# A convolution, attention and step-scan kernel: shift by multiply and add, scores by fours, other orders at the seams

## The diff under test

The shift on GpSimd is written as a multiplication by -1 or 1 and an addition of the row value (kept negated in the unmasked case, and now the exponential takes no scale of -1); scores are issued for four samples at once, with eight shifted buffers; the masked output of group 3 stands ahead of the inverses of groups 0 and 1; the groups' centring, variance and scale matmuls change order; in a step with attention and feed-forward ScalarE takes all four first hidden strips; and TensorE gets matmuls whose result is not used (`spare`) at three places of that step's end.

```diff
-        NSH = 6
+        NSH = 8
...
-        LATTF = LPRE + ATTY[:NG - 1] + "ADAD" + ATTY[-1] + "AA" + "ADAD" + "AD"
+        LATTF = LPRE + ATTY[:NG - 1] + "AAAA" + ATTY[-1] + "AA" + "ADAD" + "AD"
...
-                    last = nc.gpsimd.tensor_scalar(sh[b % NSH][:, ih, :], sh[b % NSH][:, ih, :], nmax[:, b, ih:ih + 1], 1.0,
-                                                   ALU.subtract if masked else ALU.add, ALU.mult)
+                    last = nc.gpsimd.tensor_scalar(sh[b % NSH][:, ih, :], sh[b % NSH][:, ih, :], -1.0 if masked else 1.0,
+                                                   nmax[:, b, ih:ih + 1], ALU.mult, ALU.add)
...
-            for n in range(B // 2):
-                if n + 2 < B // 2:
-                    wait(pe, s_nm if masked else s_cp, base, 2 * n + 2 - (0 if masked else B))
-                    scores_pe(pe, (2 * n + 4, 2 * n + 5), keys)
-                turn_pe(pe, base, 2 * n)
-                if n % 2 == 0 and n:
-                    weigh_pe(pe, base, t, k0, n // 2 - 1)
-                turn_pe(pe, base, 2 * n + 1)
+            for g in range(NG):
+                if g + 1 < NG:
+                    wait(pe, s_nm if masked else s_cp, base, GB * (g + 1) - (0 if masked else B))
+                    scores_pe(pe, range(GB * (g + 1), GB * (g + 2)), keys)
+                for q in range(GB):
+                    turn_pe(pe, base, GB * g + q)
+                    if q == 1 and g:
+                        weigh_pe(pe, base, t, k0, g - 1)
...
             centred(2)
+            variance(2)
+            centred(3)
             scale(0)
             scale(1)
-            variance(2)
-            centred(3)
+            variance(3)
             scale(2)
-            variance(3)
             spare(bank[1], 4)
             scale(3)
...
                     outputs(t, k, (0, 1))
+                    spare(bank[5], 6)
                     t.drained(pe, k)
                     hidden(r, 1)
+                    spare(bank[3], 4)
                     next_step(pe, b, reg_r, reg_op, reg_code)
                     t.drained(pe, k + 2 + GB)
                     outputs(t, k + 2 + GB, (2, 3))
                     weight_products()
+                    spare(bank[6], 4)
...
-                nc.scalar.activation(flat(probT[b]), bank[4 + b % 2][:, :], ACT.Exp, scale=-1.0 if masked else 1.0).then_inc(s_P, 1)
+                nc.scalar.activation(flat(probT[b]), bank[4 + b % 2][:, :], ACT.Exp).then_inc(s_P, 1)
...
-                    hidden(t, K_HF, 0)
+                    hidden(t, K_HF, 0, range(GB))
...
-                    if b in (10, 14):
-                        output((b - 10) // GB)
+                    if b % GB == 3 and b >= 2 * GB:
+                        output(b // GB - 2)
...
+            masked_output(3)
             inverted(0)
             inverted(1)
-            masked_output(3)
             inverted(2)
...
                     t = Tasks(LATTF, dve.snap(reg_task), dve.snap(reg_da), dve.snap(reg_dd))
-                    hidden(t, K_HF, 0)
                     pick_op(r)
```

More of the change, by code:

```diff
@@ L1096, in token0, with hidden @@
                     act.reg_alu(reg_ffns, reg_ffns, 1, ALU.add)
-                def hidden(t, k, gp):
-                    for q in (0, 2):
+                def hidden(t, k, gp, strips=(0, 2)):
+                    for q in strips:
                         t.filled(act, k + q)
```

## The program it belongs to

```python
x = x + conv51(gn(x), weight[:, IDX] + kpe)          # 16 x 32 x 16 x 16, depthwise
t = tokens(x)                                        # 16 samples, 256 tokens, 32 channels
t = t + attn(ln(t))                                  # one masked attention, mask from a spike scan
t = t + steps(ln(t))                                 # 33 steps, most of them skipped
# attn:  scores = where(mask, Q K^T * scale, -inf); w = softmax(scores); out = (w V) Wo + bo
# step:  op = argmax(h[0, 0, :19]); y = softmax(q k^T) v wo[op] if am[op]
#        z = relu(h w1[op] + b1[op]) w2[op] + b2[op]   if fm[op]
return from_tokens(t)
```

## The kernel as it stood

| | us |
|---|---|
| median of 3 runs (lowest, highest) | 211.02 (210.61, 212.21) |
| the profiled execution | 209.71 |
| its span in the profile | 207.6 |
| busy PE / DVE / ACT / POOL | 170.0 / 115.3 / 90.4 / 83.9 |

### Profiler output for the unedited kernel

One profiled execution on the slowest core, in us unless ns is written; L12 is line 12 of the kernel. 1 busy time (PEld: TensorE's weight loads), 2 busy tenths in 40 slices (PEclk: granted clock), 3 DMA queues, 4 the chain that ended last, 5 costly groups with the idle time before them and its releaser, 6 DMA issues.

```text
span 207.6 us, 4356 instructions
## 1 busy us (share of the span) xinstructions
PE 170.0 (82%) x1443; PEld 103.9 (50%) x1447; DVE 115.3 (56%) x265; ACT 90.4 (44%) x179; POOL 83.9 (40%) x157
## 2 busy tenths in 40 slices
PE   8999978795296999497599888999885789998932
PEld 6878742354153455244454355766542467666410
DVE  2435689399665217604742626546975054487772
ACT  2555404175023213215313635966553167665530
POOL 2930000008079999994220007656300065655000
PEclk9999999999559679759955799999999589999995
DMA  6800000000000000000100000000000000000003
GB/s 169 285 3 0 3 1 2 0 3 3 0 0 2 3 0 0 0 3 0 24 0 3 6 19 3 0 0 3 2 3 24 2 0 0 0 0 0 0 0 104
DMA packets 3019, 3.48 MB, mean 17 GB/s; under 512 B 505, under 2 KB 2361, under 8 KB 3002
## 3 DMA queue, kind: packets, MB, share of 16 engines
q1 hardware_dynamic: 2858, 3.00, 4.8%
q10 hardware_dynamic: 144, 0.25, 0.4%
HBM read 2.73 MB, written 0.53 MB: 16 GB/s over the span
## 4 chain that ended last, share of the span: by engine, by line
PE 47%; DVE 19%; POOL 18%; issue 8%; ACT 5%; DVEq 1%; ACTq 0%; POOLq 0%
POOL shifted L453 17%; PE bank L550 8%; PE bank L568 7%; PE bank L636 5%; DVE mem L1279 4%; PE bank L582 3%; PE bank L834 3%; PE bank L588 3%; PE bank L654 3%; PE bank L533 2%; ACT shifted L950 2%; PE bank L841 2%; DVE big L1447 2%; PE bank L621 2%; DVE sinv L1326 2%
## 5 line engine op out<-in xcount | busy, mean ns | idle before, releaser
L453 POOL TENSOR_SCALAR shifted<-shifted,nmax 128x256 f32<-128x256 f32 x96 | 65.5, 701 | 43.6 <-DVE nmax L1321 36.8
L963 ACT ACTIVATE big<-bank 128x512 f32<-128x512 f32 x48 | 28.1, 599 | 38.7 <-PE bank L568 38.7
L568 PE MATMUL bank<-ident,shifted 128*128 128x128 f32 x192 | 30.2, 293 | 7.7 <-POOL shifted L453 6.2
L1321 DVE TENSOR_REDUCE nmax<-shifted 128x2 f32<-128x512 f32 x32 | 21.5, 683 | 23.3 <-ACT shifted L950 23.0
L568 PEld LDWEIGHTS bank<-ident,shifted 128*128 128x128 f32 x192 | 21.3, 146 | 20.7 <-POOL shifted L453 13.5
L950 ACT ACTIVATE shifted<-bank 128x512 f32<-128x512 f32 x32 | 19.2, 600 | 8.7 <-PE bank L550 8.7
L1326 DVE RECIPROCAL sinv<-bank 128x256 f32<-128x256 f32 x12 | 20.9, 1745 | 0.5 <-PE bank L588 0.5
L1317 DVE CUSTOM_DVE_ANT_0 shifted<-bank,negm 128x256 f32<-128x256 f32 x32 | 11.6, 420 | 13.6 <-PE bank L550 13.6
L550 PE MATMUL bank<-hT,qT 32*128 32x256 f32 x128 | 16.8, 434 | 0.0
L582 PE MATMUL bank<-big,v 128*32 128x256 f32 x192 | 14.6, 426 | 0.7 <-ACT big L963 0.7
L588 PE MATMUL bank<-big,onesc 128*32 128x256 f32 x192 | 14.3, 420 | 0.0
(11 more groups left out here) (170 smaller groups left out, 235.9 us busy)
## 6 DMA issues: line engine op xcount, KB each, us to landing
xrev<-xrev_dram SPq DMA_DIRECT2D x1, 512.0 KB, 4.9
xin<-xtok_dram SPq DMA_DIRECT2D x1, 512.0 KB, 5.3
out_dram<-outT SPq DMA_DIRECT2D x2, 256.0 KB, 2.7
maskc<-maskc_dram SPq DMA_DIRECT2D x1, 256.0 KB, 5.3
kx<-kx_dram ACTq DMA_DIRECT2D x1, 248.0 KB, 3.0
wf<-wf_dram SPq DMA_DIRECT2D x3, 81.0 KB, 1.9
wx<-wx_dram SPq DMA_DIRECT2D x1, 216.0 KB, 3.4
constf<-constf_dram SPq DMA_DIRECT2D x1, 186.0 KB, 4.9
```

Of the source, the lines that this page charges most:

```text
L453: last = nc.gpsimd.tensor_scalar(sh[b % NSH][:, ih, :], sh[b % NSH][:, ih, :], nmax[:, b, ih:ih + 1], 1.0, ALU.subtract if masked else ALU ...
L568: mm = pe.transpose(bank[4 + b % 2][:, jh * S + ih * P:jh * S + (ih + 1) * P], sh[b % NSH][:, ih, jh * P:(jh + 1) * P], ident)
L963: nc.scalar.activation(flat(probT[b]), bank[4 + b % 2][:, :], ACT.Exp, scale=-1.0 if masked else 1.0).then_inc(s_P, 1)
L1321: m = nc.vector.tensor_reduce(nmax[:, b, :], sh[b % NSH][:, :, :], AX.X, ALU.max, negate=True)
```

## Forecast, written ahead of the run

The prediction took GpSimd's slow subtract shifts to bound the masked attention. Gains of 14.5, 4, 2, 0.8 and 1.2 us summed to 22.5 us, so 211.0 would become 188.5 us, range 183 to 196.

## On the chip

New time over old: 0.905, so faster.

| | before | after |
|---|---|---|
| median of 3 runs, us (lowest, highest) | 211.02 (210.61, 212.21) | 192.33 (189.68, 192.57) |
| span of the profiled execution, us | 207.6 | 187.9 |
| busy GpSimd, us | 83.9 | 62.9 |
| busy TensorE, us | 170.0 | 156.9 |

The ratio is 0.905, 95% interval 0.893 to 0.918: the kernel became faster by some 18.7 us.

The account below looks back on a forecast made before the run.

Parts of the forecast that it names:

- subtract on GpSimd: Masked shifts on GpSimd: subtract makes them 1147 ns each; multiply and add should cost about 478 ns in all 96.
- Scores by fours in the unmasked steps: Two unmasked steps: scores for four samples at once save at most 5.8 us; 4 us counted, since ScalarE comes close behind.
- the ends of the steps: End of both unmasked steps: ScalarE taking all four first hidden strips starts the last reciprocal 0.4 us earlier, 0.8 us gained.
- the clock: Second unmasked step and the end: fillers may keep the clock up; some 4 us of halved work, 1.2 us counted.
- The masked stage: Masked attention: faster GpSimd shifts, with one set of score banks, shorten it from 36.6 to 22 us, 14.5 us gained.
- The last output ahead of the inverses: After masked attention: group 3 starts about 2 us earlier, groups 0 and 1 wait for it anyway; 2 us gained.
- The way to be slower: All three attentions: multiply and add with pointer second runs at 1147 ns, about 238 us; slower by over 1% given 0.04.

## Looking back

### Why the prediction was right, and which terms were mis-sized

The prediction was 188.5 us, range 183 to 196; 192.33 us were measured. The main cause is the one it named: subtract on GpSimd. The 32 masked shifts took 1147 ns each and take 479 ns as multiply and add, with nothing else about the tile changed; GpSimd's busy time fell by 21.0 us. With this edit alone put into the old kernel, the time fell from 210.9 to 198.3 us, 12.6 of the whole gain of 18.7. Six forms of the shift side by side in one masked stage showed that the operation sets the price: 1141 to 1150 ns with a subtract and a second operation, 928 ns with the subtract alone, 481 ns with multiply and add.

That the sum came near is in part luck. It had 22.5 us; the two profiled executions differ by 19.7. Scores by fours in the unmasked steps gave 2.2 us less than counted and the ends of the steps 1.4 us less, while the second unmasked attention, which starts at the higher clock now, gave 2.3 us apart from the fours, 1.1 us more than counted for the clock.

*The masked stage, 14.5 us expected.* Measured 14.8 between the spikes and the first token's row: 40.1 to 25.3 us. The shift alone brought 12.0 of them, and with the change complete but scores in pairs the stage was 27.7 us, so scores by fours are worth 2.4 us in it once the shift is fast. The prediction named fours for the unmasked steps only, so that its 14.5 us were met is partly chance. It expected less than the 21.4 us freed on GpSimd because there is one set of score banks, handed to and fro. With the shift alone the trace shows another limit, TensorE's own work: it was busy 23.4 of the 23.7 us between the first and the last shift. The prediction had counted some 18 us for its turns, scores and weighings there, which the rows that it names don't give in full; they were 23.0 us with scores in pairs and 19.4 by fours.

*Scores by fours in the unmasked steps, 4 us expected: this is the mis-sized term.* They gave 0.9 us in the first, 29.0 to 28.1, and as much in the second, whose stretch is 29.0 us with pairs put back and 28.1 without. The step "at most 5.8, ScalarE comes close behind, so 4" counted ScalarE's sum and not its order. TensorE may start the next four scores only when the last of four copies is done, and ScalarE did one copy ahead of each exponential, so three exponentials stood inside the loop from scores to scores, and the last of them waited 0.8 us for a turn that TensorE does behind the weighing. From the second scores to the third this made 5.80 us, with TensorE idle 0.75 us ahead of the third. Moving the scores behind a turn moved that wait (27.9 us the attention), and putting the copies two by two ahead of the exponentials took it away: 4.98 us there and 26.9 us the attention. That is some 2.1 us in each attention against pairs, near the 4 us expected for both; pairs with the copies in that order weren't run, so how much of it belongs to the fours is open. The other half of the argument held: sixteen pieces of four samples take 1.15 us, eight pieces of two take 1.06. The Trainium skill (TensorEngine Tiling (Array Packing), Key Properties) says that different tiles of the array can execute in parallel; these two durations agree with it for the four strips of 32 rows.

*The last output ahead of the inverses, 2 us expected.* The norm became 1.8 us shorter, but 0.9 of that came with the shift alone, where the order was the old one. The order did what was said to its own piece: the residual of the last group was done 7.2 us after the first token's row instead of 9.1. Then the chain that ended last, in the kernel after, shows what stood in the way (start us, us, what):

```profile
92.74 1.15 PE bank L778 x2
93.89 0.33 issue
94.22 1.49 PE bank L616 x3
95.70 1.15 PE bank L778 x2
```

The last product with its scale (the second line 778) needed a VectorE result that was ready at 93.87 us, and started at 95.70 behind filler matmuls (line 616, matmuls whose result is not used) that the kernel before has too; there the same wait was 0.7 us. This is read from the traces; it wasn't tried without those fillers.

*The ends of the steps, 0.8 us gain expected; 0.6 us were lost.* The prediction said that ScalarE's taking four hidden strips would let the last reciprocal start 0.4 us earlier, and it let the new fillers cost nothing. The reciprocal did start 0.3 us earlier. But in the end of the first step, in the kernel after, the normed output was ready at 139.0 us and the next hidden matmuls started at 139.8, behind fillers that began at 138.6, because the strips of ScalarE had moved the output matmuls ahead of them to 137.4. Without the fillers these hidden matmuls came 5.6 us after the start of the end stretch, and 6.3 with them; before the change it was 6.0. In the last step that decides: its end took 13.9 us without the fillers, 14.6 with them, and 14.3 before; part of the 0.4 us against before is the clock, since the last output matmuls took 1.93 us then and 1.07 in both later kernels. In the first step it doesn't, 11.8 us with and without (11.4 before): without the fillers the clock falls already there, and the sixteen output matmuls behind the hidden ones took 1.93 us, at a granted clock of 0.50, instead of 1.07. So the earlier reciprocal was real, the fillers took it back, and even without them the two ends together were no shorter than before (25.8 against 25.7 us).

*The clock, 1.2 us expected.* At the start of the second unmasked step the granted clock was 0.56 before, and sixteen score pieces took 2.02 us; with the fillers it was 1.00 and 1.15 us. Without the fillers, and all else changed, it was 0.51 and 2.02 us, and that attention 2.4 us longer. So they do hold it, and in that attention for twice the time that was counted. That they shorten the kernel is not shown: 0.6 us go at the last step's end, and the medians were 191.1 us without them and 192.3 with them.

*The way to be slower, 238 us.* It would have needed multiply and add at the slow price in all three attentions; all 96 took 476 to 482 ns. Its sum isn't written out: two unmasked stages at 36.7 instead of 21.8 us would give 240.8 us, so some 3 us of the other gains must be counted against it.

### What to carry to other kernels

Compare two instructions of the same tile on the same engine before blaming a stage: 1147 against 478 ns without scatter pointed to the operation, and the forms side by side in one stage showed it; a sign moved into a multiplication can be worth a stage. When work is batched more coarsely, follow the loop from one batch to the next through the other engines' orders: what stands between the last input of a batch and its start counts, not the engines' sums. A filler matmul costs nothing only while no wait ends behind it; after a reorder, look again at the fillers that were there already. A filler that holds the clock in one stretch has shortened the kernel only when the total says so.

### What the runs showed of the hardware

- On GpSimd, on a 128 x 256 tile of f32, tensor_scalar with a subtract and a second operation took 1141 to 1150 ns in the mean of each form, a lone subtract 928 ns, and every single one with add and multiply (either order, either operand a pointer) 476 to 486 ns. I had expected the difference between subtract and add, but not that the subtract alone would be cheaper than the pair by some 220 ns.
- The stretch up to the spikes, whose code no kernel changes, took 55.7 to 58.5 us in the executions profiled. The traces show two places. VectorE's first copy of a bank started at 6.1 to 7.3 us; and in the two longest, 58.2 us (scores in pairs again) and 58.5 us (copies two by two), eight matmuls (line 715) took 3.45 and 3.47 us instead of 1.89, at a granted clock of 0.76 from 38 to 45 us instead of 1.00. What makes either so is left open; it is why differences of 1 to 2 us between totals were not read as results here.
